# Seven unread matrix products per step in the mask waits of a top-64 attention

**Trace summary.** The page is one execution under the profiler, slowest core; times in us unless marked ns, Lnnn a source line. Parts: engine busy times, 40 slices in busy tenths (PEclk is TensorE's granted clock), DMA queues, the critical chain, the costliest instruction groups (busy, mean ns, idle before and its releaser), DMA issues. The chain is left out here.

```text
span 3970.6 us, 47098 instructions
## 1 busy us (share of the span) xinstructions
PE 3222.8 (81%) x17496; PEld 1605.0 (40%) x17496; DVE 2468.2 (62%) x3663; ACT 1488.0 (37%) x2258; POOL 1007.4 (25%) x593
## 2 busy tenths in 40 slices
PE   5788888788867799779798689798689798688797
PEld 1222222222225566444345345345345245245245
DVE  1888888888875533555655555655554764645764
ACT  3444444444423333231533222443222443223442
POOL 1666656666640000020400030400020400110300
PEclk7788888898877799889678799678799678799678
DMA  1000000000000100200000200000200000200000
GB/s 50 0 1 1 12 1 12 1 1 1 1 2 3 37 18 18 95 1 1 9 1 1 92 1 1 9 1 1 92 1 1 8 1 1 92 1 1 9 1 3
DMA packets 24804, 57.71 MB, mean 15 GB/s; under 512 B 8925, under 2 KB 14527, under 8 KB 22540
## 3 DMA queue, kind: packets, MB, share of 16 engines
q1 hardware_dynamic: 24588, 54.84, 3.9%
HBM read 50.63 MB, written 1.05 MB: 13 GB/s over the span
## 5 line engine op out<-in xcount | busy, mean ns | idle before, releaser
L238 POOL TENSOR_TENSOR mamba_states<-mamba_states,mamba_c_of_state 128x1024 f32<-128x1024 f32 x256 | 601.8, 2355 | 396.1 <-DVE mamba_states L203 396.1
L203 DVE TENSOR_TENSOR_SCAN mamba_states<-mamba_da,bank 128x1024 f32<-128x1024 f32 x256 | 584.7, 2284 | 7.9
L285 ACT ACTIVATE mamba_da<-bank 128x1022 f32<-128x1022 f32 x256 | 261.6, 1022 | 574.6 <-PE bank L392 448.1
L380 PE MATMUL bank<-mamba_dtu,mamba_selectors 32*128 32x512 f32 x1024 | 377.7, 741 | 56.0 <-DVE mamba_states L203 56.0
L165 DVE TENSOR_TENSOR bank<-bank,mamba_b_of_state 128x1024 f32<-128x1024 f32 x256 | 311.8, 1218 | 155.0 <-PE bank L380 153.8
L392 PE MATMUL bank<-mamba_dt,mamba_a_of_state 32*128 32x512 f32 x1024 | 379.1, 737 | 4.0 <-ACT mamba_da L285 4.0
L804 POOL MEMSET x3context_t_three_times<- 128x9 f32 x4 | 0.4, 107 | 783.3 <-POOLq L2309 587.5
L380 PEld LDWEIGHTS bank<-mamba_dtu,mamba_selectors 32*128 32x128 f32 x1024 | 101.9, 207 | 216.7 <-DVE mamba_states L203 112.7
L2253 DVE SCALAR_TENSOR_TENSOR sa_exp<-bank,sa_exp 128x1024 f32<-128x1024 f32 (+3 forms) x128 | 105.2, 822 | 128.4 <-PE bank L1942 128.4
L2245 DVE TENSOR_SCALAR sa_won<-bank 128x1024 f16<-128x1024 f32 x128 | 153.7, 1219 | 48.5 <-PE bank L1882 48.5
L1568 DVE TENSOR_TENSOR lt_decayed<-bank,lt_decay 128x1024 f32<-128x1024 f32 (+3 forms) x128 | 104.9, 824 | 114.4 <-PE bank L1502 114.4
(11 more groups left out here) (474 smaller groups left out, 6626.0 us busy)
## 6 DMA issues: line engine op xcount, KB each, us to landing
lt_decay<-in_lt_decay SPq DMA_DIRECT2D x4, 4096.0 KB, 16.6
gm_w<-in_gm_w SPq DMA_DIRECT2D x8, 1024.0 KB, 5.8
moe_w<-in_moe_w SPq DMA_DIRECT2D x18, 256.0 KB, 2.8
lt_wq<-in_lt_wq SPq DMA_DIRECT2D x4, 1024.0 KB, 18.6
mamba_w_x_and_taps<-in_mamba_taps SPq DMA_DIRECT2D x4, 640.0 KB, 3.9
lt_rope<-in_lt_rope SPq DMA_DIRECT2D x4, 512.0 KB, 17.7
lt_wo<-in_lt_wo SPq DMA_DIRECT2D x4, 512.0 KB, 20.5
mamba_w<-in_mamba_w SPq DMA_DIRECT2D x4, 404.0 KB, 4.3
```

Of the source, the lines that this page charges most:

```text
L203: v.tensor_tensor_scan(hs[:, g % RH, :, :].rearrange("p f s -> p (f s)"), dA[:, g % RD, :, :].rearrange("p f s -> p (f s)"), psU(g).rearra ...
L238: p.tensor_tensor(h, h, Cn[:, task % 2, None, :].broadcast_to([P, 2, S]), ALU.mult).then_inc(s["m_hc"], 1)
L285: a.activation(dA[:, i % RD, :, 1:S], psA[:, :, 1:S], ACT.Exp).then_inc(s["m_da"], 1)
L380: ins = t.matmul(psU(i)[:, j, :], sU[rows, q, :], dtu[rows, k % 2, f, :], start=True, stop=True)
```

**Old kernel.**

| what | before |
|---|---|
| median of 3 runs (lowest, highest) | 3976.02 us (3967.7, 3979.97) |
| the profiled execution's own time, its span | 3972.38 us, 3970.6 us |
| granted TensorE clock, mean of the span | 0.826 |
| the same, 3660 to 3960 us (last batch, this stage and what follows) | 0.73 |
| VectorE idle before `select` (L2253), all batches | 128.4 us, until the values of L1942 are there |
| TensorE clock, last batch, step 1: 3766 to 3768, 3768 to 3770, 3770 to 3776, 3776 to 3778, 3778 to 3782 us | 1.00, 0.92, 0.50, 0.87, 1.00 |
| the same, step 2: 3800 to 3809, 3809 to 3825, 3825 to 3833, 3833 to 3844 us | 0.90, 0.50, 0.50, 0.93 |
| the same, step 3: 3844 to 3851, 3851 to 3853, 3853 to 3867 us | 1.00, 0.65, 0.50 |

**Computes.**

```python
q = _sparsify_last_dim_topk(proj(wq), feature_keep)
k = _sparsify_last_dim_topk(proj(wk), feature_keep)
v = _sparsify_last_dim_topk(proj(wv), feature_keep)
scores = jnp.einsum('bhqd,bhkd->bhqk', q, k) / math.sqrt(HEAD_DIM)
scores = jnp.where(causal[None, None], neg_inf, scores)
topk_vals, topk_idx = jax.lax.top_k(scores, k_keep)
sparse_scores = _scatter_last(jnp.full_like(scores, neg_inf), topk_idx, topk_vals)
attn = jax.nn.softmax(sparse_scores, axis=-1)
out = jnp.einsum('bhqk,bhkd->bhqd', attn, v)
```

**Patch.** Before masks 2 and 3 of the steps m = 1 to 3, TensorE waits until the exponents of the pair 2m - 1 are done, and then makes three (mask 2) or four (mask 3) float16 products of 128 x 128 by 128 x 512 into bank 6, a scores bank. Nobody reads them; the next score starts the bank anew. Only then do the waits and the eight products of the mask itself follow.

```diff
+                def keep_busy_beside(m, times):
+                    t.wait_ge(s["ex"], TB * 2 * m)
+                    for _ in range(times):
+                        t.matmul(ps[6][:, :], identh, rank[:, 0, :], start=True, stop=True)
+
                 def seen(m, i):
 
                     n = G * m + i
                     if i >= 2 and m == 0:
                         keep_busy(0, 3)
+                    if i >= 2 and m >= 1:
+                        keep_busy_beside(m, 3 if i == 2 else 4)
                     if m == 0:
                         t.wait_ge(s["ctd"], 2)
```

**Effect.** New time over old: 1.0047, so close to no change.

The changed kernel took 3992.17 us (median of 8 runs, 3984.93 to 4006.12) against 3975.57 us before: ratio 1.0047, interval 1.0033 to 1.0062. It is slower by 17 us. The prediction was 3960 us, with faster as the likeliest side; its range ended at 3984.

What follows compares the result with a forecast made beforehand. The prediction took a loop through TensorE, often at half clock, to bound the masked steps. Eight steps gaining 2.5 us and four losing 1 gave 16 us off 3975.57 us: 3960 us, range 3938 to 3984.

Steps and rivals of the forecast that it cites:

- That TensorE's clock bounds this stage: Masked steps: a loop through TensorE bounds the stage, VectorE's select waits for value products every round, and TensorE long runs at half clock.
- That the products hold the clock in eight of the twelve steps, each gaining 2.5 us: Masked steps: fillers keep the clock up in eight, gaining 2.5 us each; the other four lose 1 us each; 16 us altogether.
- The gap of 1.30 us ahead of the fourth mask: TensorE's idle time before the fourth mask: four new products, 1.05 us at full clock, were to fit into it.
- That the wait and the three products together cost about 0.5 us: Third mask: its products start about 1.1 us later; VectorE is busy meanwhile, so about 0.5 us reaches the chain.
- The rival of 3994 us: All masked steps: clock falls anyway, seven half-price products delay each by 1.5 us, 18 us altogether; slower by over 0.3%: chance 0.17.

**Why the prediction was wrong.**

**The main cause.** In each of 12 steps (m = 1 to 3, in each of the four batches) TensorE makes four masks; the attention of one batch is called the stage here. The change puts a wait for ScalarE's exponents ahead of the third one, and TensorE idles 0.49 us there in each step. With that wait the clock falls to half (0.50, 1.2 GHz) around the third and fourth masks in spite of the new products; with the same products and no such wait it stays up around them. The wait alone, with all products left out, took 3992.79 us, ratio 1.0041, as much as the whole change with 1.0047. The same three and four products with the three sent to a bank that needs no wait for the exponents took 3936.86 us, ratio 0.9905; that kernel with only the wait put back took 4000.35 us, ratio 1.0055.

The wait alone and the whole change lose about the same, but not in the same way. The mean granted clock says so, from 100 us of the stage to its end in the last batch (times of the stage count from its first ScalarE table load; the columns are start:end, length, TensorE busy, clock). In order: before, the change, the wait alone, the products without the wait:

```profile
3767.81:3906.97 139.16, 127.33 (x1199) 0.74 0.00 1
```

```profile
3786.62:3929.11 142.49, 133.28 (x1220) 0.77 0.01 1
```

```profile
3784.80:3927.42 142.62, 130.69 (x1199) 0.71 0.01 1
```

```profile
3742.26:3867.78 125.52, 113.74 (x1216) 0.92 0.01 1
```

The wait alone loses by a lower clock. The change has a slightly higher clock than before and loses because its products stand at half price ahead of the masks.

**That TensorE's clock bounds this stage: right.** With the three products sent to the bank that needs no wait, the clock was 1.00 around the masks in all three steps, and the stage took 225.5 us a batch instead of 239.2. VectorE's `select`, which needs TensorE's value products, then waited 100.3 us for them in all, before the change 128.4.

**That the products hold the clock in eight of the twelve steps, each gaining 2.5 us: the step that failed.** In the last batch the clock held around the third and fourth masks in none of the three steps. In step 1 it fell at the same 102 us of the stage as before the change. The gap of 1.30 us ahead of the fourth mask, on which the forecast built, begins only after that moment (at 102.2 us, before the change): the four products put into it began at 102.9 us and took 1.91 us at half clock instead of 1.05. The three products kept the clock up when they started some 0.4 us sooner, with the exponents and not behind them; six behind the wait kept it up past that moment of step 1 too (with four at the fourth mask 3971.21 us, ratio 0.9988). Where the clock did hold around the masks in all three steps, the gain was larger than forecast: 13.7 us a batch, some 4.6 us a step.

**That the wait and the three products together cost about 0.5 us, the part that VectorE doesn't cover: right as a delay in step 1, wrong as an account of the wait.** The third mask's eviction came 0.53 us late in step 1, and 1.5 us late in the other two, where the three ran at half clock. The wait alone moved the third mask not at all and the fourth by 0.15 us. But with that shift the clock, which before had risen again about 109 us into the stage, stayed at half up to 119, and the stage lost 3.46 us. The forecast priced the wait as time on a chain and never asked what it would do to the clock that the products were there to hold.

**The rival of 3994 us: right in time, and mostly in mechanism.** It said that the clock falls all the same and that the products at half price push each step back by 1.5 us, 18 us in all. Measured at the fourth mask were 1.05, 2.2 and 2.2 us in the three steps; of these 5.4 us the clock's earlier return gave back 3.7, and 1.6 more were lost between step 3's fourth mask and the end of the stage. That leaves 3.3 us in each of three batches; the second batch of the profile lost 7.7, which makes 17.7 us of stage time in that run. It left out the wait: it took the products' own time for the cause, but with three more of them the kernel was faster, and with the same seven and no wait it was faster than before the change.

**How far a change of the clock's phase reaches.** With the four products of the fourth mask alone the stage was 3.2 us shorter, yet the kernel took 1.0002 of before: the cross attention behind it took 43.65 us up to its next table load instead of 41.21, at a granted clock of 0.81 instead of 0.89. The fastest kernel paid 2.4 us there too.

TensorE at either level agrees with a page: the Trainium skill, "TensorE: Matmul & The Clock Gate", section "Wait — 56ns, not 53.3ns?", gives 215.7 ns from start to start of products of 512 columns at full clock and 426.7 ns at half. The trace agrees: four took 1.03 us and 1.91 us, and with one alone at 0.379 and 0.631 us that makes 0.217 and 0.426 us for each further one.

**What stays open.** Why the clock falls with the wait was not shown. Idle time alone doesn't decide it: six products behind the same wait, with the same 0.49 us idle, held the clock past 102 us in step 1. A half clock that lasts in step 1 isn't peculiar to the wait either: with the four products at the fourth mask alone and no wait at the third it lasted up to 129 us. Whether the three products without the wait would have been enough without the four was not run. Why the second batch of the changed kernel's profile lost 7.7 us and the others 3.3 is shown only as far as that the clock was at half through more of its steps 2 and 3.

**What to carry to other kernels.**

Before filler work is put into a wait, look in the clock's windows for the moment at which the clock falls, and put the work ahead of it: filler in the longest gap can be too late, and is then paid at half clock, as here with 1.91 us instead of 1.03. Choose a destination for the filler whose release is already fulfilled, such as the bank that the next real product will overwrite, since a new wait of 0.4 us turned a gain of 0.95% into a loss of 0.55%. And test such a change by its wait alone: in the trace the masks moved by 0.15 us, and the kernel took 0.41% longer.

**What the runs showed of the hardware that was not expected.**

The clock fell and rose in the same places of the stage in all four batches of the kernel before (half from 102 to 108.5 us, then from 119, 139.5 and 184 us, to within half a microsecond), so what it costs repeats in each batch and is not noise.

The stage lengths of all nine kernels, four batches each, lie in six groups: 225.5 to 226.0, 232.4 to 232.7, 235.8 to 236.7, 239.1 to 239.2, 242.5 to 243.4 and 245.9 to 246.8 us. Between two groups lie some 3 us or more, and the kernel with the wait alone, whose fourth mask came 0.15 us late in step 1, lies one group above the kernel before.

The clock fell at 102 us although TensorE's longest gap in the 5 us before was 0.60 us before the change and 0.49 us in the changed kernel. The busy time of those 5 us doesn't tell the kernels apart: the changed kernel, in which the clock fell, shows 4.43 us, both kernels with six products, in which it held at 102 us, show 4.43 us too, and the one with three and four products and no wait, in which it also held, shows 4.81 us. And a fall could last: in step 2 before the change the clock was at 0.50 for some 27 us in which TensorE's rows show it busy nearly throughout, while 7 us were enough in step 1.
